# A vision tower on one core: separate instruction orders for the engines in the last attention, and constant matmuls on TensorE ahead of three stages

### What is the reference?

```python
Q = (src @ Wq.T + bq).reshape(B, T, H, hd)
K = (src @ Wk.T + bk).reshape(B, T, H, hd)
V = (src @ Wv.T + bv).reshape(B, T, H, hd)
logits = jnp.einsum('bqhd,bkhd->bhqk', Q, K) * scale
logits = gamma * _zscore_last(logits, T)
probs = jax.nn.softmax(logits, axis=-1)
attn = jnp.einsum('bhqk,bkhd->bqhd', probs, V).reshape(B, T, D)
attn = attn @ Wo.T + bo
x = _layernorm(src + attn, ln1_g, ln1_b)
gate_scores = jax.nn.softmax(x @ Wg.T + bg, axis=-1)
```

### What does the change do?

TensorE gets a helper that issues fp32 matmuls of the identity with itself into a bank that nobody reads. It issues 24 ahead of the attention with rounding, 20 ahead of the last attention, and 14 at the end of each of the two routers. In the last attention ScalarE, VectorE and GpSimd get order lists of their own. The step "qkv" is split into keys, values and queries. The copy of two transposed probability blocks goes from VectorE to ScalarE. In the norm behind the output projection VectorE no longer waits for the reciprocal deviation: it subtracts the mean and multiplies by the gain in one scalar_tensor_tensor, and GpSimd computes the deviation, multiplies by it and adds the bias in one step of its own.

```diff
+WARM_Q = 24
+WARM_EXPERTS = 14
+WARM_Z = 20
...
+        def constant_matmuls(pe, bank, n):
+
+            for _ in range(n):
+                pe.matmul(PS[:, bank, 0:P], ident, ident, start=True, stop=True)
...
             mm.then_inc(r_counted, 1)
+            pe.wait_ge(oT_ready, TILES)
+            if layer == 1:
+                pe.wait_ge(z_oT_ready, ALL)
+            constant_matmuls(pe, 4, WARM_EXPERTS)
...
+            pe.wait_ge(m_act_ready, NT0)
+            constant_matmuls(pe, 4, WARM_Q)
             pe.wait_ge(set_up, 3)
             for stage, u in bodies(ORDER_Q, NQ):
...
-        ORDER_Z = [("norm", 1), ("norm2", 6), ("square", 3), ("exp", 4), ("qkv", 2), ("oT", 5), ("stats", 0),
-                   ("scored", 3), ("centre", 2), ("pT", 4), ("own", 4), ("cls", 3), ("kept", 2), ("root", 3),
-                   ("x2T", 6), ("pv", 4), ("oproj", 5), ("mask", 2), ("logits", 6), ("scale", 3),
-                   ("xT", 1), ("scores", 2)]
+        ORDER_Z = [("cls", 3), ("vproj", 2), ("kept", 2), ("pT", 4), ("oT", 5), ("qproj", 2), ("logits", 8),
+                   ("pv", 4), ("x2T", 7), ("oproj", 5), ("xT", 1), ("scores", 2), ("kproj", 1)]
+        ORDER_Z_ACT = [("square", 3), ("kproj", 2), ("kept", 2), ("exp", 4), ("vproj", 2), ("pT", 4), ("qproj", 2),
+                       ("oT", 5), ("mask", 2), ("x2T", 7), ("xT", 1)]
+        ORDER_Z_DVE = [("scored", 3), ("centre", 2), ("pT", 4), ("norm", 1), ("logits", 8), ("oT", 5), ("stats", 0),
+                       ("pv", 4), ("scale", 3), ("oproj", 5)]
+        ORDER_Z_POOL = [("qcls", 1), ("norm2", 6), ("own", 4), ("root", 3), ("stats", 0), ("scale", 3)]
         ALL = TILES
-        PAIRS_ONLY = ("norm", "stats", "qkv", "centre", "own", "xT", "mask", "cls")
-        NZ = {s: TILES + (s not in PAIRS_ONLY) for s, _ in ORDER_Z}
+        PAIRS_ONLY = ("norm", "stats", "kproj", "vproj", "qproj", "qcls", "centre", "own", "xT", "mask", "cls")
+        NZ = {s: TILES + (s not in PAIRS_ONLY) for o in (ORDER_Z, ORDER_Z_ACT, ORDER_Z_DVE, ORDER_Z_POOL) for s, _ in o}
...
+            def bank0_taken(stage, u):
+
+                wait(pe, z_xT_ready, issued_before(ORDER_Z, NZ, "xT", stage, u))
+                wait(pe, z_v_taken, issued_before(ORDER_Z, NZ, "vproj", stage, u))
+                wait(pe, z_oT_ready, before_z("oT", stage, u))
+                wait(pe, z_x2T_ready, before_z("x2T", stage, u))
+
+            def bank1_taken(stage, u):
+
+                wait(pe, z_k_taken, issued_before(ORDER_Z, NZ, "kproj", stage, u))
+                wait(pe, z_q_taken, issued_before(ORDER_Z, NZ, "qproj", stage, u))
+
             def to_features(u):
                 pe.wait_ge(z_src, u + 1)
-                wait(pe, z_xT_ready, u)
-                wait(pe, z_v_taken, issued_before(ORDER_Z, NZ, "qkv", "xT", u))
-                wait(pe, z_oT_ready, before_z("oT", "xT", u))
-                wait(pe, z_x2T_ready, before_z("x2T", "xT", u))
+                bank0_taken("xT", u)
                 for c in range(C):
                     mm = pe.transpose(PS[0:96, 0, c * P:(c + 1) * P], X1[:, tile_of(u), 96 * c:96 * c + 96], ident)
                 mm.then_inc(z_xT_done, 1)
 
-            def qkv(u):
+            def features(u, a):
+                x, n = (z_clsT, IMAGES) if u == 0 else (z_xT[u % 2], P)
+                for oc in range(C):
+                    for c in range(C):
+                        at = a * D + 96 * oc
+                        mm = pe.matmul(PS[0:96, 1, (a * C + oc) * P:(a * C + oc) * P + n],
+                                       w_small_at("qkv2", c, at, at + 96), x[0:KC[c], c],
+                                       start=c == 0, stop=c == C - 1)
+                return mm
+
+            def keys(u):
                 pe.wait_ge(z_xT_ready, u + 1)
+                bank1_taken("kproj", u)
+                features(u, 1).then_inc(z_k_done, 1)
+
+            def queries(u):
+                pe.wait_ge(z_xT_ready, u + 1)
+                bank1_taken("qproj", u)
+                features(u, 0).then_inc(z_q_done, 1)
+
+            def values(u):
+                pe.wait_ge(z_xT_ready, u + 1)
+                bank0_taken("vproj", u)
                 x, n = (z_clsT, IMAGES) if u == 0 else (z_xT[u % 2], P)
-                wait(pe, z_q_taken, u)
-                wait(pe, z_k_taken, u)
-
-                def features(a, done):
-                    for oc in range(C):
-                        for c in range(C):
-                            at = a * D + 96 * oc
-                            mm = pe.matmul(PS[0:96, 1, (a * C + oc) * P:(a * C + oc) * P + n],
-                                           w_small_at("qkv2", c, at, at + 96), x[0:KC[c], c],
-                                           start=c == 0, stop=c == C - 1)
-                    mm.then_inc(done, 1)
-
-                features(1, z_k_done)
-                wait(pe, z_oT_ready, before_z("oT", "qkv", u))
-                wait(pe, z_x2T_ready, before_z("x2T", "qkv", u))
-                wait(pe, z_v_taken, u)
                 for c in range(C):
                     mm = pe.matmul(PS[0:n, 0, C * P:C * P + D], x[0:KC[c], c], w_small_at("qkv2", c, 2 * D, 3 * D),
                                    start=c == 0, stop=c == C - 1)
                 mm.then_inc(z_v_done, 1)
-                pe.wait_ge(z_k_taken, u + 1)
-                features(0, z_q_done)
 
...
             def p_t(u):
                 pe.wait_ge(z_ex_ready, u)
-                wait(pe, z_pT_ready_a, u - 1)
+                wait(pe, z_pT_ready, u - 1)
                 wait(pe, z_o_ready, before_z("pv", "pT", u))
-                wait(pe, z_pT_ready_v, u - 1)
                 wait(pe, z_var2, before_z("oproj", "pT", u))
...
             def out_t(m):
                 pe.wait_ge(z_o_ready, m)
-                wait(pe, z_oT_ready, m - 1)
-                wait(pe, z_xT_ready, before_z("xT", "oT", m) + 1)
-                wait(pe, z_v_taken, before_z("qkv", "oT", m) + 1)
-                wait(pe, z_x2T_ready, before_z("x2T", "oT", m))
+                bank0_taken("oT", m)
                 transposed(m, z_o[m % 2], z_oT_done)
 
...
+            pe.wait_ge(q_s_taken, PAIRS)
+            constant_matmuls(pe, 6, WARM_Z)
             pe.wait_ge(set_up, 4)
             pe.wait_ge(h_quant, TILES)
...
                 act.wait_ge(z_s_done, m)
                 wait(act, z_w_ready, m - 1)
+                wait(act, z_squares, m - 1)
                 act.activation(sq[0:n].rearrange("p j g t -> p j (g t)"), PS[0:n, 4:7, 0:4 * TOK], ACT.Square)\
                     .then_inc(z_sq_ready, 1)
...
-            for stage, u in bodies(ORDER_Z, NZ):
+            for stage, u in bodies(ORDER_Z_ACT, NZ):
...
                 elif stage == "pT" and u > 0:
                     act.wait_ge(z_pT_done, u)
                     wait(act, z_pv_done, u - 2)
-                    copy(pT[i][:, 0:4], PS[:, 7].rearrange("p (b t) -> p b t", b=4)).then_inc(z_pT_ready_a, 1)
+                    copy(pT[i][:, 4:6], PS[:, 2, 0:2 * P].rearrange("p (b t) -> p b t", b=2))
+                    copy(pT[i][:, 0:4], PS[:, 7].rearrange("p (b t) -> p b t", b=4)).then_inc(z_pT_ready, 1)
...
                 v.wait_ge(z_op_done, m)
                 chain.link(v.tensor_tensor(xs[i][0:n], PS[0:n, 2, 0:D], X1[0:n, t], ALU.add))
                 chain.link(v.bn_stats(z_stats[0:n], xs[i][0:n]))
+                wait(v, z_x2_ready, m - 2)
                 v.bn_aggr(z_mv2[i][0:n], z_stats[0:n]).then_inc(z_var2, 1)
-
-            def normed(m):
-                n, i = rows_of(m), m % 2
-                v.wait_ge(z_rstd2_ready, m)
-                wait(v, z_x2_ready, m - 2)
-                v.tensor_scalar(x2n[i][0:n], xs[i][0:n], z_mv2[i][0:n, 0:1], z_rstd2[i][0:n], ALU.subtract, ALU.mult)\
-                    .then_inc(z_x2n, 1)
+                v.wait_ge(z_var2, m)
+                v.scalar_tensor_tensor(x2n[i][0:n], xs[i][0:n], z_mv2[i][0:n, 0:1], ROW("ln1_g")[0:n],
+                                       ALU.subtract, ALU.mult).then_inc(z_x2n, 1)
...
-                elif stage == "pT":
-                    v.wait_ge(z_pT_done, u)
-                    wait(v, z_pv_done, u - 2)
-                    v.tensor_copy(pT[i][:, 4:6], PS[:, 2, 0:2 * P].rearrange("p (b t) -> p b t", b=2))\
-                        .then_inc(z_pT_ready_v, 1)
...
-            def root2(m):
-                n, i = rows_of(m), m % 2
-                g.wait_ge(z_var2, m)
-                wait(g, z_rstd2_ready, m - 1)
-                chain.link(g.tensor_scalar(z_eps2[0:n], z_mv2[i][0:n, 1:2], EPS_LN, None, ALU.add))
-                g.tensor_tensor(z_rstd2[i][0:n], z_eps2[0:n], c_minus_half[0:n], ALU.pow).then_inc(z_rstd2_ready, 1)
-
             def scaled(m):
                 n, i = rows_of(m), m % 2
                 g.wait_ge(z_x2n, m)
-                wait(g, z_x2_ready, m - 1)
-                chain.link(g.tensor_tensor(x2g[0:n], x2n[i][0:n], ROW("ln1_g")[0:n], ALU.mult))
```

(58 more changed lines are left out.)

### What did one profiled run look like?

How to read it: one execution, slowest core, us unless ns; L and a number is a source line. 1 busy time by engine, 2 the same in 40 slices (tenths; PEclk the granted TensorE clock), 3 DMA queues, 4 the chain that set the end, 5 groups by cost and what they waited for, 6 DMA issues and landing times. The chain is left out here.

```text
span 970.5 us, 19578 instructions
## 1 busy us (share of the span) xinstructions
PE 772.5 (80%) x5993; PEld 676.9 (70%) x5994; DVE 490.9 (51%) x1557; ACT 297.2 (31%) x817; POOL 362.4 (37%) x538
## 2 busy tenths in 40 slices
PE   3888788647999949898599988998656899999910
PEld 3666566436999838676378877887555799999910
DVE  2666466451112156989556777776535122112167
ACT  1223222202333314555243444443200233333300
POOL 0434334203444322434135566655310344444351
PEclk9999899657999967989656777776555799999965
DMA  6334520105666331000011012122001466666334
GB/s 200 109 119 148 150 92 28 33 20 168 176 181 181 90 103 33 18 14 5 2 18 18 17 42 42 40 40 65 22 22 58 132 186 180 175 180 183 118 92 115
DMA packets 84439, 87.77 MB, mean 90 GB/s; under 512 B 41649, under 2 KB 69450, under 8 KB 84236
## 3 DMA queue, kind: packets, MB, share of 16 engines
q1 hardware_dynamic: 71644, 66.74, 25.6%
q0 software_dynamic: 5760, 13.77, 4.4%
q10 hardware_dynamic: 6960, 6.32, 2.4%
HBM read 67.89 MB, written 14.21 MB: 85 GB/s over the span
## 5 line engine op out<-in xcount | busy, mean ns | idle before, releaser
L921 ACT ACTIVATE scratch<-banks,scratch 128x128 f32<-128x128 f32 x360 | 99.4, 376 | 206.4 <-PE banks L898 206.4
L907 PE MATMUL banks<-w_sb,scratch 128*128 x720 | 132.6, 335 | 0.0
L907 PEld LDWEIGHTS banks<-w_sb,scratch 128*128 128x128 f32 x720 | 115.4, 190 | 7.0
L868 POOL DMA_INDIRECT results<-scratch,result_of x60 | 59.2, 987 | 154.5 <-DVE scratch L942 150.6
L942 DVE TENSOR_TENSOR scratch<-banks,rows_sb 128x192 f32<-128x192 f32 x60 | 21.5, 358 | 180.8 <-PE banks L907 180.8
L892 PE MATMUL banks<-scratch,w_slots 128*128 128x128 f32 x720 | 92.8, 280 | 0.0
L892 PEld LDWEIGHTS banks<-scratch,w_slots 128*128 128x128 f32 x720 | 87.8, 197 | 0.0
L860 POOL DMA_INDIRECT scratch<-tokens,token_of x60 | 58.5, 975 | 75.5 <-issue 48.6
L491 ACT ACTIVATE scratch<-banks 96x256 f32<-96x256 f32 (+3 forms) x117 | 42.2, 373 | 142.3 <-PE banks L381 72.7
L1156 ACT ACTIVATE scratch<-banks,scratch 96x260 f32<-96x260 f32 (+3 forms) x97 | 52.9, 600 | 53.6 <-PE banks L1058 23.6
L1466 PE MATMUL banks<-scratch,w_small_sb 96*96 96x128 f32 (+3 forms) x272 | 55.9, 372 | 13.3 <-ACT scratch L1627 13.3
(11 more groups left out here) (265 smaller groups left out, 1501.8 us busy)
## 6 DMA issues: line engine op xcount, KB each, us to landing
w_slots<-in_w SPq DMA_DIRECT2D x60, 288.0 KB
w_slots<-in_w SPq DMA_DIRECT2D x180, 96.0 KB
w_sb<-in_w SPq DMA_DIRECT2D x12, 576.0 KB, 4.2
scratch<-in_x_feat SPq DMA_DIRECT2D x16, 384.0 KB, 3.1
tokens<-x_tok SPq DMA_DIRECT2D x17, 192.0 KB
scratch<-results ACTq DMA_DIRECT2D x16, 192.0 KB, 2.6
scratch<-scratch ACTq DMA_DIRECT2D x16, 168.0 KB, 2.4
tokens<-x_tok SPq DMA_DIRECT2D x17, 96.0 KB
```

Source lines behind the costliest of these rows:

```text
L868: g.indirect_dma_start(out=y_dram, out_offset=bass.IndirectOffsetOnAxis(ap=RESULT[:, k - 4:k - 3], axis=0), in_=YG[t % 2], in_offset=None) ...
L907: mm = pe.matmul(PS[:, 6 + k2, 0:D], HIDT[k2][:, k], W2[:, bass.ds(e, 1), k].rearrange("p a d -> p (a d)"), start=k == 0, stop=k == FFK - 1)
L921: last = act.activation(HIDT[k2][:, n], PS[:, 2 + 2 * k2 + n // PAIRS_FF, n % PAIRS_FF * P:(n % PAIRS_FF + 1) * P], func, bias=bias[k2][:, ...
```

### What were the times without the change?

| | before |
|---|---|
| time, median of 3 runs | 974.45 us (974.23 to 977.76) |
| time of the profiled execution | 972.38 us |
| its span | 970.5 us |
| TensorE matmul busy | 772.5 us (80%) |
| VectorE busy | 490.9 us (51%) |
| GpSimd busy | 362.4 us (37%) |
| ScalarE busy | 297.2 us (31%) |
| mean granted TensorE clock | 0.816 |

### What happened to the run time?

The kernel now needs 5.0% less time.

| | before | after |
|---|---|---|
| time, median | 975.59 us (4 runs, 974.23 to 977.76) | 927.91 us (4 runs, 922.5 to 931.41) |
| ratio, with 95% interval | | 0.9504 (0.9452 to 0.9557) |
| span of the profiled execution | 970.5 us | 924.6 us |
| mean granted TensorE clock | 0.816 | 0.858 |

The account below looks back on a forecast made before the run. The prediction held that in the last attention no engine fills the tile period and the common order causes waits. It summed 974 - 32 + 3 - 7 = 938 us, taken as 943 for periods at half clock, range 918 to 966.

Parts of the forecast that it names:

- The common order makes engines wait for each other, and separate ones take it out: Last attention: no engine fills the 11.7 us tile period; separate orders per engine were to bring it to about 9.7 us.
- 9.7 us per tile in place of 11.7, 32 us: Last attention: separate orders were to shorten each tile from 11.7 to about 9.7 us, 32 us over 16 tiles.
- VectorE's replacement instruction takes 0.4 us, which leaves VectorE 8.1 us: Last attention: 0.4 us for the 1.53 us normalising instruction's replacement, and a 0.4 us copy moved, leave VectorE about 8.1 us per tile.
- Deeper lags lengthen the drain by 3 us: End of the last attention: deeper lags (logits 8 in place of 6) were to lengthen the drain by some 3 us.
- The constant matmuls bring 7 us: Stage starts: 1 us from each of two expert stages, 4 from attention with rounding, 2 from last attention, less 1.
- The 4 us ahead of the attention with rounding: Attention with rounding: the constant matmuls in idle time before it were to raise the clock and gain 4 us.
- the 5 us of allowance: Whole kernel: added to the 938 us sum, giving 943 us, because some periods would still fall to half clock.
- The slower end (990 us, orders that cross): Last attention: engines wait early for what others have late; one us more per tile and longer drain, about 990 us.

### Why was the prediction right, and where it was off?

**The main cause.** The gain of 47.7 us hangs on the new order of the steps in the last attention, lags included, which breaks a circuit of waits between four engines. With the whole change in place but the old order of steps, the kernel took 973.9 us against 975.1 before. At full clock its tile took 10.4 us while no engine was busy for more than 7.9 us of it. In the changed kernel a tile takes 8.4 us and VectorE is busy for 8.0 of them. The order acts twice. It takes out about 2 us of waiting per tile at full clock. And TensorE's clock no longer falls in the middle of the stage: in the kernel before tiles of 10.2 us alternated with tiles of 13.6 us, and in every second tile TensorE waited 2.0 us for ScalarE's copy of the keys. With the new order its longest wait in a tile is 0.5 us, and the clock stays at full speed for some 100 us on end, with TensorE busy for 7.84 of 8.4 us. By the Trainium skill (TensorE: Matmul & The Clock Gate, HAM oscillation — how this bites in real kernels) waits that recur in every turn of a loop can throw the clock back in every turn; its case is a loop that waits for DMA. The trace of the old order shows the like with waits between engines: two tiles with a wait of 2.36 us each at a granted clock of 1.00, then a tile with a wait of 2.40 us at 0.74. How much of the gain is waiting and how much is clock was not run apart.

**"The common order makes engines wait for each other, and separate ones take it out": right, but "separate" was not the point.** With one new list for all four engines the kernel took 933.6 us, against 927.9 with four. With TensorE's new list alone and the old order elsewhere it took 999.6 us. What counts is that the lists fit each other.

**No single hold-up is the cause.** Two are shown. ScalarE's copy of the keys stood behind an exp that waits for GpSimd. The swap of these two neighbours brought about 18 us where the rest of the change was in place (ratio to the kernel before 0.9802 in place of 0.9983). In the kernel before it brought only 4.1 us, and there VectorE's copy of two transposed blocks, late behind a 1.53 us norm, then held TensorE for 1.9 us. A lighter VectorE is not the cause by itself either: with the constants, the split, the new norm and the moved copy but the old order the kernel took 973.9 us, with the constants alone 967.5. That lifting one wait uncovers the next is read from these timelines; the new order with the old norm and the old copy was not run. A further hold-up, that VectorE computed the next tile's scale behind the residual and the norm, where the new list has it ahead of them, is read from the timelines too (GpSimd waited 1.7 us for that scale with the keys already moved, and not at all in the steady tiles of the changed kernel). It was not run by itself.

**"9.7 us per tile in place of 11.7, 32 us": the term that was mis-sized.** The tile measured 8.42 us, and the 15 periods gave 42.2 us. The 9.7 us lie 1.6 above the busiest engine of the forecast (VectorE, 8.1 us), and 5 us more were added to the sum for periods at half clock. In the steady part there is next to nothing of either: VectorE is busy for 8.0 us of 8.4, TensorE for 7.8.

**"VectorE's replacement instruction takes 0.4 us, which leaves VectorE 8.1 us": wrong in both parts, right in the sum by luck.** The instruction takes 0.95 us. The 9.6 us that the forecast started from are the busy time of one stretch of 11.6 us; over ten tiles of the kernel before VectorE was busy for 9.0 us per tile. From 9.0 the 0.6 us of the norm and the 0.4 us of the copy leave 8.0. The form of the instruction is of no account: with the old form at the new place the kernel took 927.4 us.

**"Deeper lags lengthen the drain by 3 us": not seen in the sum.** From the last scores to router 1 it went from 60.5 to 56.8 us. What the lags cost by themselves was not run.

**"The constant matmuls bring 7 us": right in the sum, wrong in the places.** Taking them out cost 6.3 us, adding them to the kernel before brought about 8 us. The 4 us ahead of the attention with rounding did not come: that stretch took 3.0 us longer in the changed kernel. From its first transposition to its last projection the three profiled kernels without the constants took 127 to 131 us, the eight with them 126 to 132. 24 of them end 4.3 us before the first real work. They paid at experts 1, where the rest of the program took 210.4 to 210.6 us with them and 212.3 to 213.2 without, and at the start of the last attention (12.7 to 10.9 us, and fewer slow tiles after it). At experts 0 nothing is seen: in the changed kernel the transposes of the first two tiles waited 0.97 and 1.07 us for the DMA that gathers their tokens, and the clock was back at 0.50 behind them.

**The misses partly cancel.** The spans differ by 45.9 us where 31 were forecast. The tiles gave 10 us more than forecast, the drain 7, and the 5 us of allowance were not needed; against that, the stretches in which the 7 us of the constants were looked for add up to no gain; a part of what the constants bring lies in the tiles.

**The slower end (990 us, orders that cross) was real.** TensorE's new list against the old lists of the others gave 999.6 us.

### What carries over to other kernels?

Where several engines walk a software pipeline and none is busy for the whole period, follow the timeline of one period from a wait to the instruction that ends it and on to what stands ahead of that on its engine, until the circle closes; the steps on it that need not be there are what a new order moves. Put on each engine first what another engine's wait in the same period depends on, and give TensorE other work between a projection and the use of its copy: with such an order the copy of the keys could stand behind exp again and the tiles still took 8.4 us. Judge such a change with all its parts together, since lifting one hold-up may only uncover the next. Where TensorE's clock falls behind its waits, taking them out can gain more than their own length.

### What did the runs show of the hardware?

Two forms of a VectorE instruction, started while GpSimd multiplied a tile of 128x780, ended only behind it. The norm with two inputs in SBUF started at 563.47 us, during a GpSimd multiplication of 1.49 us that ran from 562.71 to 564.20, and took 0.95 us; where GpSimd was idle, in the kernel with the old order, the same instruction took 0.42 us. The `tensor_scalar` form took 1.53 us when it started 0.08 us behind that multiplication (588.18 against 588.10) and 0.85 us when it started 0.77 us behind. By the Trainium skill (SBUF — State Buffer, Who interferes with whom) a VectorE instruction with two SBUF inputs contends with a GpSimd instruction that reads SBUF, `tensor_scalar` can too, and whoever issues first holds the shared ports while the other waits. The trace agrees, and what the wait costs is set by when the instruction starts more than by its form. Not every GpSimd instruction does it: beside one of 2.31 us on 128x12 a `tensor_scalar` of the same 128x192 took 0.37 us. A VectorE reduction that reads only banks ran from 613.27 to 614.21 us beside a GpSimd multiplication (612.73 to 614.22) and took its usual 0.94 us. Four lines of the changed kernel:

```profile
562.71 1.49 POOL L1901 TENSOR_TENSOR scratch<-scratch 128x780 f32<-128x780 f32 x1
...
563.47 0.95 DVE L1781 SCALAR_TENSOR_TENSOR scratch<-scratch,rows_sb 128x192 f32<-128x192 f32 x1
...
567.75 2.31 POOL L1894 TENSOR_TENSOR scratch<-scratch 128x12 f32<-128x12 f32 x1
...
568.47 0.37 DVE L1846 TENSOR_SCALAR x_tok<-h_tok,scratch 128x192 f32<-128x192 f32 x1
```

TensorE's clock fell with rather short idle times. With the old order and all else changed, a tile with 7.8 us of matmul time in 10.5 us ran at 1.00 and the next one at 0.74; with 7.8 in 8.4 us the clock stayed up. In the tile at 0.74 it fell from full to half speed at about 627.7 us, 1.6 us behind the end of a wait of 2.40 us, and TensorE then worked without a break until it rose at about 641.3 us. A busy TensorE is thus not by itself a sign of full clock: without the constants it was busy for all of 23 us in the last attention at a mean clock of 0.56.
